# A two-layer hypergraph network: a new order of v, z and q, and row sums of squares by one-column matmuls

## The diff under test

ScalarE scales z's first tile before it rounds the last tile of v. VectorE sets two blocks of the next graph's H between v and z in place of four, and the other six later; four of them now stand in the q stage, from which two row sums have moved behind it. GpSimd squares tiles 3 and 5. The sum of squares is split into three bf16 parts in turn by ScalarE and GpSimd. TensorE multiplies each block of 128 nodes with a column of ones, behind q's second and sixth tile, and VectorE reads the column without the diagonals.

```diff
-                for g in range(G):
+                def high_v(g):
                     h, b = g // DB, g % DB
                     act.wait_ge(v_set, n * G + g + 1)
                     nc.scalar.activation(v_high[:, b, h * BANK:(h + 1) * BANK], v_bank[:, g, :], ACT.Copy,
                                          scale=SHRINK).then_inc(v_high_set, 1)
+                for g in range(G - 1):
+                    high_v(g)
-                for t in range(LAG + 1):
+                scale_z(0)
+                high_v(G - 1)
+                for t in range(1, LAG + 1):
                     scale_z(t)
                 for t in range(T):
                     if t + LAG + 1 < T:
                         scale_z(t + LAG + 1)
                     square_hidden(t)            # now not tiles 3 and 5: POOL_SQUARES
                     if t == HB:
-                        split_sum(0)
-                split_sum(1)
+                        first_part(0)
+                    elif t == T - 2:
+                        second_part(0)
+                first_part(1)
+                second_part(1)
...
+                def first_part(h):
+                    act.wait_ge(sqsum_set, n * CH * (HB - 1) + (h + 1) * (HB - 1))
+                    if not first:
+                        act.wait_ge(sum_done, (n - 1) * CH + h + 1)
+                    nc.scalar.activation(parts[:, 0, h, :], sqsum[:, h, :], ACT.Copy).then_inc(sum_first, 1)
+                def second_part(h):
+                    act.wait_ge(sum_rest, n * CH + h + 1)
+                    nc.scalar.activation(parts[:, 1, h, :], sqsum[:, h, :], ACT.Copy).then_inc(sum_second, 1)
...
+                def sum_remainder(h):
+                    pool.wait_ge(sum_first, n * CH + h + 1)
+                    nc.gpsimd.tensor_tensor(sqsum[:, h, :], sqsum[:, h, :], parts[:, 0, h, :],
+                                            ALU.subtract).then_inc(sum_rest, 1)
+                def third_part(h):
+                    pool.wait_ge(sum_second, n * CH + h + 1)
+                    nc.gpsimd.tensor_tensor(parts[:, 2, h, :], sqsum[:, h, :], parts[:, 1, h, :],
+                                            ALU.subtract).then_inc(sum_third, 1)
+                def power(i):
+                    pool.wait_ge(veps_set, n * PAIRS + i + 1)
+                    nc.gpsimd.tensor_tensor(rstd[:, 2 * i:2 * i + 2], veps[:, 2 * i:2 * i + 2], half[:, 0:2],
+                                            ALU.pow).then_inc(rstd_set, 1)
+                sum_remainder(0)
+                third_part(0)
+                sum_remainder(1)
+                power(0)
+                third_part(1)
...
                 def node_sums(h):
                     dve.wait_ge(sum_done, n * CH + h + 1)
-                    for j in range(h * KH, (h + 1) * KH):
-                        i = j % KH
-                        nc.vector.scalar_tensor_tensor(diagonal[:, i, :], ...
-                    nc.vector.tensor_scalar(meansq[:, h * KH:(h + 1) * KH], sumsq[:, h * KH:(h + 1) * KH], EPS, None,
-                                            ALU.add).then_inc(meansq_set, 1)
+                    nc.vector.tensor_scalar(meansq[:, h * KH:(h + 1) * KH], banks[SUM_BANK[h]][:, 0:KH], 1.0 / DH,
+                                            EPS, ALU.mult, ALU.add).then_inc(meansq_set, 1)
...
                 def sum_squares(h):
-                    pe.wait_ge(sum_lo, n * CH + h + 1)
+                    pe.wait_ge(sum_third, n * CH + h + 1)
-                    for part in range(2):
-                        mm = nc.tensor.matmul(banks[SUM_BANK[h]][:, :], ones[:], parts[:, part, :],
-                                              start=(part == 0), stop=(part == 1))
+                    for i in range(KH):
+                        for part in range(3):
+                            mm = nc.tensor.matmul(banks[SUM_BANK[h]][:, i:i + 1], parts[:, part, h, i * P:(i + 1) * P],
+                                                  ones16[:], start=(part == 0), stop=(part == 2))
                 for j in range(K):
-                    if j == 1:
+                    if j == 2:
                         sum_squares(0)
+                    if j == PAIRS + 2:
+                        sum_squares(1)
                     if j == PAIRS:
-                        sum_squares(1)
                         pe.wait_ge(relu_set, (n + 1) * T)
```

More of the change, by code:

```diff
@@ L30 @@
 LAG = 2
+POOL_SQUARES = (3, 5)
 SPLIT = 4096.0
@@ L106, in graph_kernel @@
         junk = sb("junk", [P, C])
-        diagonal = sb("diagonal", [P, KH, P])
         b2_row = sb("b2_row", [P, D])
@@ L113, in graph_kernel @@
         dinvT = sb("dinvT", [K, P])
-        ones = sb("ones", [P, P], F32R)
         scaled_lo = sb("scaled_lo", [P, 2, D])
@@ L119, in graph_kernel @@
         parts_bytes = nc.sbuf_base
-        parts = sb("parts", [P, 2, BANK], F32R)
+        parts = sb("parts", [P, 3, CH, BANK], BF16)
         beta_cols = nc.alloc_sbuf_tensor_at("beta_cols", [P, HB, P], F32, offset=parts_bytes)
@@ L133, in graph_kernel @@
         dinv = sb("dinv", [P, K])
-        sumsq = sb("sumsq", [P, K])
         meansq = sb("meansq", [P, K])
@@ L154, in graph_kernel @@
         ident_zero, ident_set, half_set = sem("ident_zero"), sem("ident_set"), sem("half_set")
-        mean_set, ones_set = sem("mean_set"), sem("ones_set")
+        mean_set = sem("mean_set")
         ident16_set, ones16_set = sem("ident16_set"), sem("ones16_set")
@@ L175, in graph_kernel @@
         z_main_done, z_scaled = sem("z_main_done"), sem("z_scaled")
-        relu_set, square_set, sqsum_set = sem("relu_set"), sem("square_set"), sem("sqsum_set")
-        sum_hi, sum_lo, sumsq_set, meansq_set = sem("sum_hi"), sem("sum_lo"), sem("sumsq_set"), sem("meansq_set")
+        relu_set, sqsum_set = sem("relu_set"), sem("sqsum_set")
+        square_scalar, square_pool = sem("square_scalar"), sem("square_pool")
+        sum_first, sum_rest, sum_second, sum_third = (sem("sum_first"), sem("sum_rest"), sem("sum_second"),
+                                                      sem("sum_third"))
+        meansq_set = sem("meansq_set")
         nvar_set, veps_set, rstd_set = sem("nvar_set"), sem("veps_set"), sem("rstd_set")
@@ L345, in graph @@
                                          scale=SHRINK).then_inc(v_high_set, 1)
-                def split_sum(h):
+                for g in range(G - 1):
+                    high_v(g)
+                def first_part(h):
                     act.wait_ge(sqsum_set, n * CH * (HB - 1) + (h + 1) * (HB - 1))
[L349 to L353, removed]
+                    if not first:
[4 more added lines that the diff above has]
+                    nc.scalar.activation(parts[:, 1, h, :], sqsum[:, h, :], ACT.Copy).then_inc(sum_second, 1)
                 if first:
@@ L363, in square_hidden @@
                     h, b = t // HB, t % HB
+                    if t in POOL_SQUARES:
+                        return
                     act.wait_ge(relu_set, n * T + t + 1)
@@ L373, in square_hidden @@
                     nc.scalar.activation(square[:, b % 2, :], hidT[:, b, h * BANK:(h + 1) * BANK],
-                                         ACT.Square).then_inc(square_set, 1)
-                for t in range(LAG + 1):
+                                         ACT.Square).then_inc(square_scalar, 1)
+                scale_z(0)
+                high_v(G - 1)
+                for t in range(1, LAG + 1):
                     scale_z(t)
@@ L447, in _ @@
             nc.gpsimd.memset(w2[:, :, D:D + 1], 1.0 / DH).then_inc(mean_set, 1)
-            nc.gpsimd.memset(ones[:].bitcast(F32), 1.0).then_inc(ones_set, 1)
             pool.wait_ge(half_set, 1)
@@ L471, in graph @@
                 for h in range(CH):
[L472 to L475, removed]
+                    t = POOL_SQUARES[h]
+                    b = t % HB
+                    pool.wait_ge(relu_set, n * T + t + 1)
+                    pool.wait_ge(sqsum_set, n * CH * (HB - 1) + 2 * h + 1)
+                    nc.gpsimd.tensor_tensor(square[:, b % 2, :], hidT[:, b, h * BANK:(h + 1) * BANK],
+                                            hidT[:, b, h * BANK:(h + 1) * BANK], ALU.mult).then_inc(square_pool, 1)
+                def sum_remainder(h):
[7 more added lines that the diff above has]
+                def power(i):
                     pool.wait_ge(veps_set, n * PAIRS + i + 1)
@@ L478, in graph @@
                                             ALU.pow).then_inc(rstd_set, 1)
+                sum_remainder(0)
[3 more added lines that the diff above has]
+                third_part(1)
+                for i in range(PAIRS):
+                    if i > 0:
+                        power(i)
                     for j in (2 * i, 2 * i + 1):
@@ L680, in graph @@
                     set_h16(n + 1, 0)
-                    set_h16(n + 1, 1)
                 if not first:
@@ L684, in graph @@
                 if not last:
-                    set_h16(n + 1, 2)
-                    set_h16(n + 1, 3)
```

(68 more changed lines are left out.)

## The computation

```python
H = (adj != 0).astype(x.dtype); w = adj.reshape(N, -1)[:, :C]
Dn = 1 / einsum('nce,ne->nc', H, w); Be = 1 / H.sum(axis=1)      # 0 where the sum is 0
def conv(x, W, b):
    xw = einsum('ncd,hd->nch', x, W)
    m = Be[:, :, None] * einsum('nce,nch->neh', H, xw)
    return Dn[:, :, None] * einsum('nce,neh->nch', H, m) + b
h = relu(conv(x, W1, b1))
h = (h - mean(h)) * rsqrt(var(h) + 1e-5) * gamma + beta         # over the 512 hidden values
y = conv(h, W2, b2) + x
r = x + y
out = (r - mean(r)) / sqrt(var(r) + 1e-5)
```

## The kernel as it stood

| | |
|---|---|
| time, median of 3 runs | 756.57 us (754.37 to 756.96) |
| profiled execution: its time, its span | 759.36 us, 757.4 us |
| TensorE busy (matmuls) | 711.9 us, 94% |
| VectorE busy | 584.6 us, 77% |
| ScalarE busy | 351.6 us, 46% |
| GpSimd busy | 330.5 us, 44% |
| mean granted TensorE clock | 0.985 of full |

### One profiled run, no edit

The page is one execution under the profiler, slowest core; times in us unless marked ns, Lnnn a source line. Parts: engine busy times, 40 slices in busy tenths (PEclk is TensorE's granted clock), DMA queues, the critical chain, the costliest instruction groups (busy, mean ns, idle before and its releaser), DMA issues.

```text
span 757.4 us, 10824 instructions
## 1 busy us (share of the span) xinstructions
PE 711.9 (94%) x3201; PEld 576.1 (76%) x3201; DVE 584.6 (77%) x1353; ACT 351.6 (46%) x704; POOL 330.5 (44%) x357
## 2 busy tenths in 40 slices
PE   8989899898998989989999889998899998999996
PEld 7777688786887768877788677886688776888875
DVE  4879778796787967879778787787787877777934
ACT  6434275243743337342382525726167152663444
POOL 0432563435533454525544254432645425454354
PEclk9999999999999999999999999999999999999999
DMA  8416801538014460146501573035630354011001
GB/s 301 179 30 193 200 23 29 168 84 222 0 28 166 104 201 0 28 166 141 164 0 47 170 145 137 0 85 165 137 111 0 121 154 113 0 29 57 1 0 56
DMA packets 88709, 74.90 MB, mean 99 GB/s; under 512 B 69224, under 2 KB 70128, under 8 KB 88688
## 3 DMA queue, kind: packets, MB, share of 16 engines
q1 hardware_dynamic: 88688, 74.64, 35.2%
HBM read 51.52 MB, written 8.42 MB: 79 GB/s over the span
## 4 chain that ended last, share of the span: by engine, by line
PE 52%; DVE 24%; POOL 10%; issue 5%; ACT 5%; DMA 3%; DVEq 0%; SPq 0%; POOLq 0%; ACTq 0%
PE bank L1018 14%; PE bank L880 13%; PE bank L1001 10%; PE bank L887 9%; POOL feat L481 6%; DVE H L509 3%; POOL rstd L477 3%; DVE resid L565 3%; DVE sqsum L705 2%; DVE whole L763 2%; DMA adj_sb<-in_adj 2%; DVE v_mix L631 2%; DVE diagonal L738 2%; DVE sqsum L701 2%; ACT square L373 2%
## 5 line engine op out<-in xcount | busy, mean ns | idle before, releaser
L1001 PE MATMUL bank<-feat,H 128*128 128x512 f32 x512 | 127.9, 400 | 19.1 <-POOL feat L481 19.1
L1001 PEld LDWEIGHTS bank<-feat,H 128*128 128x128 f32 x512 | 94.4, 188 | 49.6 <-POOL feat L481 31.2
L887 PE MATMUL bank<-HT,mid 128*128 128x512 f32 x512 | 118.1, 390 | 0.8 <-issue 0.8
L992 PE MATMUL bank<-w,hidT 128*128 128x257 f32 x512 | 115.2, 379 | 0.0
L1018 PE MATMUL bank<-mid,HT 128*128 128x512 f32 x496 | 114.3, 390 | 0.0
L887 PEld LDWEIGHTS bank<-HT,mid 128*128 128x128 f32 x512 | 95.9, 188 | 21.6 <-issue 1.6
L992 PEld LDWEIGHTS bank<-w,hidT 128*128 128x128 f32 x512 | 96.8, 189 | 15.2
L1018 PEld LDWEIGHTS bank<-mid,HT 128*128 128x128 f32 x496 | 92.6, 188 | 20.3 <-POOL mid L485 1.3
L880 PE MATMUL bank<-feat,H 128*128 128x512 f32 x448 | 102.7, 389 | 0.0
L880 PEld LDWEIGHTS bank<-feat,H 128*128 128x128 f32 x448 | 84.1, 188 | 17.4
L527 DVE CUSTOM_DVE_ANT_0 junk<-H,w_row 128x1024 f32<-128x1024 bf16 x64 | 81.6, 1275 | 15.3 <-POOL feat L481 12.3
(11 more groups left out here) (97 smaller groups left out, 1090.8 us busy)
## 6 DMA issues: line engine op xcount, KB each, us to landing
adj_sb<-in_adj SPq DMA_DIRECT2D x64, 512.0 KB, 6.0
x_sb<-in_x SPq DMA_DIRECT2D x32, 256.0 KB, 3.8
out<-resid SPq DMA_DIRECT2D x31, 256.0 KB, 2.8
w_row<-in_adj SPq DMA_DIRECT2D x8, 512.0 KB, 4.0
dinv_row<-degrees SPq DMA_DIRECT2D x8, 512.0 KB, 5.0
HT<-H SPq DMA_TRANSPOSE x56, 4.0
w<-in_w2t SPq DMA_DIRECT2D x1, 512.0 KB, 6.0
w<-in_w1t SPq DMA_DIRECT2D x1, 512.0 KB, 5.8
```

What stands on the lines that cost most here:

```text
L887: mm = nc.tensor.matmul(banks[g][:, :], mid[:, k, part * D + b * P:part * D + (b + 1) * P], HT[:, k, h * BANK:(h + 1) * BANK], start=(k == ...
L992: mm = nc.tensor.matmul(banks[Q_BANK[j]][:, 0:D + 1], hidT[:, b, j * P:(j + 1) * P], w2[:, b, :], start=(b == 0), stop=(b == HB - 1))
L1001: mm = nc.tensor.matmul(banks[P_BANK[j]][:, :], H[:, k, j * P:(j + 1) * P], feat[:, k, :], start=(k == 0), stop=(k == K - 1))
```

## A guess before measuring

TensorE was taken to bound the kernel, with two holes a graph, in z and p. The terms 3.4 + 2.4 - 2 gave about 4 us a graph, 32 us in eight, hence 722 us, range 706 to 739.

## Timing with the edit

Faster: a run takes 0.99% less time than it did.

The kernel takes 749.39 us (median of six runs, 746.76 to 750.73), against 756.22 us before (six runs, 754.35 to 758.74). The ratio is 0.9901, with a 95% interval of 0.9878 to 0.9924: faster by 1.0%, where 722 us had been forecast.

What follows compares the result with a forecast made beforehand.

Steps and rivals of the forecast that it cites:

- the sum of the terms behind z: In q, p and s: 2.4 us a graph gained in p, 2 lost to late sums, nothing lost in s.
- p's closed hole: In p, TensorE's wait for the low halves of feat, 19.1 us in all, should close: 2.4 us a graph gained.
- the sums' lateness: Behind q's second tile, TensorE waits for the sum of squares' third part: 2 to 3 us a graph lost, 2 counted.
- z's hole: In z, TensorE's wait for ScalarE's scaling of the first tile and the lower clock after it should go: 3.4 us a graph.
- The row sums have room in p and s: Row sums of the next graph moved into p and s cost nothing, as s waits for nothing there.
- The other side: GpSimd's squares and remainders take turns with VectorE, sums come 6 us late or more a graph: 768 us; slower had chance 0.04.

## Looking back

### Why the prediction was wrong

722 us had been forecast and 749.4 us were measured. The change is faster by 1.0%, and the gain comes from z, the product with W1: with the z part alone undone the kernel took 763.2 us. It is not faster by more because the first half's sum of squares now reaches TensorE and the scaling of q late, through four instructions in turn in place of two: with the first half's remainder, second and third part left out the kernel took 732.6 us, with those of both halves left out 723.0 us. A row sum of the next graph placed behind p's fourth tile costs 7.3 us more: moved, 742.1 us. (q is the product with W2, whose eight tiles are scaled in four pairs and split into a high and a low half; p and s are the two products with H behind it.)

The step that failed is the sum of the terms behind z. It set p's closed hole (2.4 us a graph gained) against the sums' lateness (2 us lost) as two terms, together a gain of about 3 us over the eight graphs, and put s at nothing. In the traces q and p together lost 7.2 us and s lost 6.9 us, while z gave 25.3 of the 27 us booked for it.

1. **z's hole closes and is worth 3.4 us a graph: right.** The wait fell from 13.6 to 0.2 us and z by 25.3 us over eight graphs; 27 us had been booked. The hole was whole in six graphs only, 3.9 us in each: the last one prepares no further graph and its z took 11.38 us already before. What z loses reaches the end almost whole, as the sum of squares starts in z: with the z part undone, z took 2.3 us more in five graphs and 3.9 in one, and the graphs became 1.9 to 2.1 and 3.7 us longer.

2. **p's hole closes, worth 2.4 us a graph, as the chain over the four pairs of q's tiles runs within q: wrong.** p's wait fell from 19.1 to 3.5 us and p by 20.4 us over the graphs, but q grew by 27.6 us. q and p are one stretch, which ends when the low half of q's last pair is ready. In the middle graphs of the trace that was 18.9 to 19.0 us behind the third part of the first half's sum: a graph whose clock fell in q took 89.93 us and one whose clock did not 89.84 us. With TensorE's wait for the sums taken away alone (first sums behind q's fourth tile) q fell by 3.4 us, p rose by as much, and the kernel took 747.2 us. With the second half's extra parts left out, which frees GpSimd behind the first sums, it took 745.6 us. So either side alone gives little, and the first half's sum, from which both start, gives 16.8 us.

3. **The sums are 2 to 3 us a graph late, of which 2 count: the place was right, the price too small.** The wait came where it was expected, 2.7 us behind q's second tile, and the clock fell behind it in five graphs of eight. q grew by 27.6 us over the graphs where 16 were booked. The reason for the lateness was the named one, with one more link: ScalarE's second part stands behind a square that waits for an addition of VectorE, and that addition takes 1.62 us in place of 0.69 beside GpSimd's remainder. By the runs, the split beyond its first part costs 26.4 us, 3.2 us in a middle graph. The new sums are still no loss against the old ones: in the new order with the old sums the kernel took 752.2 us.

4. **The row sums have room in p and s, as s waits for nothing there: wrong.** There was no wait in s because the low halves came just in time. Four row sums between p's tiles in place of three put the fourth tile's low half back, TensorE waits 0.6 us, and s takes 15.6 us in place of 14.6. With one row sum moved to the end of VectorE's work, 7.3 us came back whole.

5. **The other side, the sums 6 us late and 768 us: did not come.** GpSimd's and VectorE's instructions did take turns, but that put the sums 2.7 us late, not 6.

6. **The range.** It ran from 706 to 739 us, too narrow on the slow side: it left no room for s to lose time, and counted each of eight graphs with a gain that the first and the last did not have. The terms as written add up to 3.8 us a graph or 30 us, which is 726 us; 722 was a little beyond them.

What stays open: leaving out both halves' extra parts gives 26.4 us, the first half's 16.8 and the second's 3.8. The other 5.8 us come only with both. The one execution with the second half's parts left out that kept its clock was 11.0 us faster than 749.4, so the lower clock behind TensorE's wait may carry them; this was not tried. Nor was it tried what GpSimd's squares of tiles 3 and 5, or the four blocks of the next graph's H that VectorE now sets in q, cost by themselves. The runs that leave parts out leave computation out; they price the parts and are no better kernel.

### What to carry to other kernels

When a wait of the bottleneck engine is closed, look for the chain that sets the end of the next stage, and price the change along that chain from one fixed point (here from z's start to the last low half), not by adding the engine's holes. Two stages that end at the same event are one term: what one gives the other takes. A stage that shows no wait may still have no slack (s showed none, and one row sum more cost 7.3 us); before work is moved beside it, see by how much its last operand comes early.

### What the runs showed of the hardware

The same wait does not always cost the same clock. Behind 2.7 us without matmuls the granted clock was 0.62 over the next 4.5 us in one graph and 1.00 in another of the same execution. With the second half's parts left out one execution kept 0.997 in the mean and took 738.4 us, four others had 0.974 to 0.977 and took 745 to 746 us. With the z part undone, z took 14.92 us behind a 2.06 us wait in the second graph and 13.35 us behind the same wait in the third. So a wait of this length has two prices, and the kernels here without one were steadier: the executions of the three kernels in which TensorE waits no more than 0.8 us at a time in q and p lay within 0.7, 1.4 and 2.1 us, those of the five with a wait of 2.4 us or more before the sums within 2.5 to 8.1 us. The Trainium skill, "TensorE: Matmul & The Clock Gate", section "What's actually happening", calls the number of matmuls that run at the lower clock at a kernel's start variable from run to run. These runs show such a variation behind waits, and within one run too.

The one-column matmuls are cheap: twelve took 0.45 us, against 0.73 us for the two of 512 columns before.
